# Four quarter-row gathers per expert block, turned by VectorE instead of TensorE

## The diff under test

Each gathered row is now fetched in four quarters of 128 channels (512 bytes), by four indirect transfers, so that the quarter number runs fastest. VectorE transposes squares of 32 x 32 straight from the gathered tile into `xT`; TensorE's four transposes, their PSUM banks and VectorE's copy are gone, and the rows of the gate and up weights are reordered on the host to the channel order that this gives. Token numbers are no longer loaded block by block: eight indirect transfers at the start of the stage bring all of them into one table, which VectorE turns and multiplies by four, and for each block VectorE copies its four columns into a small tile. The routing ends with eight more small matmuls and two copies that make the list of table rows.

```diff
+                pe.wait_ge(blocks_done, 4)
+                for q in range(NB // 32):
+                    last = nc.tensor.matmul(ps_x[:, q:q + 1], lists_f[0:1, q, :, :].rearrange("a g b -> a (g b)"), ones[0:1, 0:1], start=True, stop=True)
+                last.then_inc(map_step, 1)
...
-                link(nc.vector.tensor_scalar(br_f[:, :], br_f[:, :], float(P), None, ALU.mult))
-                nc.vector.scalar_tensor_tensor(blocks.row[:, :], ps_o[0:1, 0:NB], float(CAP), br_f[:, :], ALU.mult, ALU.add).then_inc(map_done, 1)
+                link(nc.vector.scalar_tensor_tensor(br_f[:, :], ps_o[0:1, 0:NB], float(CAP // P), br_f[:, :], ALU.mult, ALU.add))
+                nc.vector.tensor_copy(lists_f[:, :, :, :], br_f[:, :].rearrange("a (q b) -> a q b", b=32).unsqueeze(2).to_broadcast([1, NB // 32, P // 32, 32])).then_inc(blocks_done, 1)
+                dve.wait_ge(map_step, 5)
+                nc.vector.tensor_copy(blocks.lists[:, :], ps_x[:, 0:NB // 32]).then_inc(map_done, 1)
...
-        step(last_turn, s)
+        (closing or step)(last_turn, s)
...
-        ids = [sb(f"ids{s}", [P, 1], i32) for s in range(4)]
-        xg = [sb(f"xg{s}", [P, C]) for s in range(4)]
+        ids = sb("ids", [P, NB // Q, P], i32)
+        rows = sb("rows", [P, NB, QS], i32)
+        quarter = [sb(f"quarter{s}", [P, QS], i32) for s in range(4)]
+        xg = [sb(f"xg{s}", [P, QS, P]) for s in range(4)]
...
-                def load_ids(j, i):
-
-                    s = i % R
-                    row = pool.value_load(blocks.row[0:1, bass.ds(R * j + i, 1)], min_val=0, max_val=SLOTS - P)
-                    wait(pool, x_in[s], 16 * (j + i // R))
-                    settled(pool, passed_pool)
-                    pool.dma_start(ids[s][:, :], ids_d[bass.ds(row, P), :]).then_inc(ids_in[s], 16)
-
                 def fetch(j, s):
 
-                    pool.wait_ge(ids_in[s], 16 * j + 16)
+                    pool.wait_ge(quartered, R * j + s + 1)
                     wait(pool, x_turned, R * j + s - R + 1)
                     settled(pool, passed_pool)
-                    nc.gpsimd.indirect_dma_start(out=xg[s][:, :], out_offset=None, in_=tn_d,
-                                                 in_offset=bass.IndirectOffsetOnAxis(ids[s][:, :], 0)).then_inc(x_in[s], 16)
-
-                def step(j, s):
-                    load_ids(j, s + 2)
-                    fetch(j, s)
+                    for f in range(QS):
+                        nc.gpsimd.indirect_dma_start(out=xg[s][:, f, :], out_offset=None, in_=tn_d.rearrange("n (q c) -> (n q) c", q=QS),
+                                                     in_offset=bass.IndirectOffsetOnAxis(quarter[s][:, f:f + 1], 0)).then_inc(x_in[s], 16)
 
                 last_turn = last_used(pool)
-                load_ids(0, 0)
-                load_ids(0, 1)
+                for q in range(NB // Q):
+                    nc.gpsimd.indirect_dma_start(out=ids[:, q, :], out_offset=None, in_=ids_d.rearrange("(n p) a -> n (p a)", p=P),
+                                                 in_offset=bass.IndirectOffsetOnAxis(blocks.lists[:, q:q + 1], 0)).then_inc(ids_in[min(q, 1)], 16)
                 for s in range(R):
-                    step(0, s)
+                    fetch(0, s)
                 with pool.Fori(1, TURNS - 1) as j:
                     with pool.If(j < last_turn):
                         for s in range(R):
-                            step(j, s)
+                            fetch(j, s)
                 for s in range(R):
-                    if s < R - 2:
-                        load_ids(last_turn, s + 2)
                     fetch(last_turn, s)
 
             @block.tensor
             def _(pe):
                 ident = k_sb[:, K_ID:K_ID + P]
 
-                def turn_x(j, i):
-                    s = i % R
-                    b = R * j + i
-                    pe.wait_ge(x_in[s], 16 * (j + i // R + 1))
-                    wait(pe, x_copied, b - 1)
-                    for c in range(CC):
-                        at = slice(c * P, (c + 1) * P)
-                        last = nc.tensor.transpose(ps_x[i % 2][:, at], xg[s][:, at], ident)
-                    last.then_inc(x_turned, 1)
...
-                    pe.wait_ge(x_copied, b + 1)
+                    pe.wait_ge(x_turned, b + 1)
...
-                    turn_x(0, 0)
                     up(0, 0, expert_of(0), weights(0))
-                    turn_x(0, 1)
...
-                    turn_x(j, s + 1)
...
-                def copy_x(j, i):
-                    dve.wait_ge(x_turned, R * j + i + 1)
-                    nc.vector.tensor_copy(xT[i % 2][:, :], ps_x[i % 2][:, :]).then_inc(x_copied, 1)
+                def quarters(j, i):
+                    b = R * j + i
+                    wait(dve, x_in[i % R], 16 * QS * (j + i // R))
+                    nc.vector.tensor_copy(quarter[i % R][:, :], rows[:, bass.ds(b, 1), :].rearrange("p a f -> p (a f)")).then_inc(quartered, 1)
+
+                def list_rows(n, first, last):
+
+                    dve.wait_ge(ids_in[n], 16 * (last - first))
+                    at = rows[:, first * Q:last * Q, :]
+                    for q in range(first, last):
+                        turned = nc.vector.transpose(rows[:, q * Q:(q + 1) * Q, :].rearrange("p k f -> p f k"), ids[:, q, :].rearrange("p (b f) -> p f b", f=QS))
+                    turned.then_inc(ids_turned, 1)
+                    dve.wait_ge(ids_turned, n + 1)
+                    nc.vector.tensor_scalar(at, at, float(QS), k_sb[:, K_GROUP:K_GROUP + 1], ALU.mult, ALU.add).then_inc(rows_set, 1)
+                    dve.wait_ge(rows_set, n + 1)
+
+                def turn_x(j, i):
+                    b = R * j + i
+                    dve.wait_ge(x_in[i % R], 16 * QS * (j + i // R + 1))
+                    wait(dve, up_done, b - 1)
+                    nc.vector.transpose(xT[i % 2][:, :].rearrange("p (k b f) -> p f k b", f=QS, b=Q),
+                                        xg[i % R][:, :, :].rearrange("p f (k a) -> p f k a", a=Q)).then_inc(x_turned, 1)
 
                 def gated(j, s):
                     dve.wait_ge(silu_done, R * j + s + 1)
                     nc.vector.tensor_tensor(h[s % 2][:, :], sg[s % 2][:, :], ps_u[s % 2][:, F:2 * F], ALU.mult).then_inc(h_done, 1)
 
                 def first():
-                    copy_x(0, 0)
+                    list_rows(0, 0, 1)
+                    for i in range(4):
+                        quarters(0, i)
+                    list_rows(1, 1, NB // Q)
+                    turn_x(0, 0)
+                    turn_x(0, 1)
                     gated(0, 0)
-                    copy_x(0, 1)
+                    quarters(1, 0)
 
                 def step(j, s):
+                    turn_x(j, s + 1)
                     gated(j, s)
-                    copy_x(j, s + 1)
+                    quarters(j + (s + 4) // R, (s + 4) % R)
+
+                def closing(j, s):
+                    turn_x(j, s + 1)
+                    gated(j, s)
 
                 def last(j):
                     gated(j, R - 1)
 
                 nc.vector.memset(zero[:, :], 0.0).then_inc(zero_set, 1)
-                pipeline(dve, R, TURNS, first, step, last, last_turn=last_used(dve))
+                pipeline(dve, R, TURNS, first, step, last, last_turn=last_used(dve), closing=closing)
...
-    wg, wu = (np.asarray(w).transpose(0, 2, 1).reshape(E, CC, P, F) for w in (L0_ffn_w_gate, L0_ffn_w_up))
+    wg, wu = (np.asarray(w).transpose(0, 2, 1).reshape(E, 4, CC, 32, F).transpose(0, 2, 1, 3, 4).reshape(E, CC, P, F) for w in (L0_ffn_w_gate, L0_ffn_w_up))
```

More of the change, by code:

```diff
@@ L46 @@
 ROUND = 12582912.0
-K_ID, K_BEFORE, K_UPTO, K_IOTA, K_P, K_END = 0, 128, 256, 320, 576, 577
+K_ID, K_BEFORE, K_UPTO, K_IOTA, K_P, K_GROUP, K_END = 0, 128, 256, 320, 576, 577, 578
 Q_ROWS, Q_COLS = 8, 16
@@ L438, in attention_and_routing @@
         be_f, br_f, slot_f, turn_f = sb("be_f", [1, NB]), sb("br_f", [1, NB]), sb("slot_f", [1, NB]), sb("turn_f", [1, 1])
+        lists_f = sb("lists_f", [1, NB // 32, P // 32, 32])
         ps_s = [ps(f"ps_s{b}") for b in range(4)]
@@ L879, in __init__, with pipeline @@
         self.slot = sb("block_slot", [1, NB], i32)
-        self.row = sb("block_row", [1, NB], i32)
+        self.lists = sb("block_lists", [P, NB // 32], i32)
         self.first = sb("expert_first", [1, E], i32)
         self.later_turns = sb("later_turns", [1, 1], i32)
-def pipeline(eng, width, count, first, step, last, link=None, links=0, last_turn=None):
+def pipeline(eng, width, count, first, step, last, link=None, links=0, last_turn=None, closing=None):
     first()
@@ L918, in expert_blocks @@
     UP, DOWN = CC * 2 * F, FC * C
+    Q = 32
+    QS = P // Q
     with ExitStack() as ctx:
@@ L931, in expert_blocks @@
         y = [sb(f"y{s}", [P, C]) for s in range(4)]
-        ps_x, ps_u, ps_h, ps_y = [[ps(f"{n}{s}") for s in range(2)] for n in ("ps_x", "ps_u", "ps_h", "ps_y")]
```

(10 more changed lines are left out.)

## What the kernel has to compute

```python
C = max(1, int(N * K * CAP_FACTOR / E))          # N 4096 tokens, K 6, E 64: 768 rows for an expert
expert_in = jnp.zeros((E, C + 1, D), x.dtype).at[se, safe_slot].set(x_flat[st])   # D 512
...
hg = jnp.einsum('ecd,efd->ecf', expert_in, w_gate)      # F 256
hu = jnp.einsum('ecd,efd->ecf', expert_in, w_up)
expert_out = jnp.einsum('ecf,edf->ecd', jax.nn.silu(hg) * hu, w_down)
...
sparse = jax.ops.segment_sum(fg[:, None] * expert_out.reshape(-1, D), dst, num_segments=N + 1)[:N]
return shared_out + sparse.reshape(B, S, D)
```

## Where the time went without the edit

| what | value |
|---|---|
| median of 3 timed runs | 3010.45 us (3008.49 to 3019.69) |
| the profiled execution | 3018.62 us, span 3017.0 us |
| TensorE (PE) busy | 2599.4 us, 86% |
| VectorE (DVE) busy | 1491.8 us, 49% |
| ScalarE (ACT) busy | 815.7 us, 27% |
| GpSimd (POOL) busy | 855.9 us, 28% |
| expert stage: first to last up matmul | 1363.0 to 2628.1 us |
| up matmuls, 1728, in that stage | 782.8 us busy |
| token transposes on TensorE, 864 | 130.1 us busy |
| down matmuls, 864 | 406.6 us busy |

### One profiled run, no edit

The page is one execution under the profiler, slowest core; times in us unless marked ns, Lnnn a source line. Parts: engine busy times, 40 slices in busy tenths (PEclk is TensorE's granted clock), DMA queues, the critical chain, the costliest instruction groups (busy, mean ns, idle before and its releaser), DMA issues. The chain is left out here.

```text
span 3017.0 us, 39507 instructions
## 1 busy us (share of the span) xinstructions
PE 2599.4 (86%) x9723; PEld 1354.2 (45%) x9724; DVE 1491.8 (49%) x2806; ACT 815.7 (27%) x1838; POOL 855.9 (28%) x989
## 2 busy tenths in 40 slices
PE   5588486318988899849999999999999999899998
PEld 3244132105555566524444444444444444344443
DVE  5999989853667666651111111111111111157777
ACT  3333122106444444301222222222222222111111
POOL 3000000001344444552222222222222222045555
PEclk8899798759999988859999999999999999999999
DMA  4033031453333332116654444565345544556665
GB/s 144 11 84 84 13 81 32 87 154 114 115 115 115 115 115 72 50 55 225 221 189 153 153 136 149 174 216 174 132 154 195 193 167 158 202 179 208 210 215 184
DMA packets 174330, 418.05 MB, mean 139 GB/s; under 512 B 33315, under 2 KB 57123, under 8 KB 164516
## 3 DMA queue, kind: packets, MB, share of 16 engines
q1 hardware_dynamic: 92836, 244.75, 25.1%
q0 software_dynamic: 45696, 107.22, 12.3%
q10 hardware_dynamic: 35712, 65.03, 5.6%
HBM read 295.88 MB, written 121.01 MB: 138 GB/s over the span
## 5 line engine op out<-in xcount | busy, mean ns | idle before, releaser
L1043 PE MATMUL ps_u<-w,xT 128*128 x1728 | 782.8, 596 | 1.3 <-DVE xT L1134 1.3
L1138 DVE TENSOR_TENSOR h<-sg,ps_u 128x256 f32<-128x256 f32 x216 | 91.0, 421 | 1046.7 <-ACT sg L1100 1046.7
L231 PE MATMUL ps_q<-xn,wt 128*128 128x512 f32 x768 | 354.4, 624 | 119.0 <-DMA wt<-in_w_qkv 112.7
L1043 PEld LDWEIGHTS ps_u<-w,xT 128*128 128x128 f32 x1728 | 313.2, 191 | 315.6 <-issue 315.2
L342 DVE SCALAR_TENSOR_TENSOR acc<-raw,tp,acc 128x4096 f32<-128x4096 f32 x96 | 430.3, 4485 | 36.4 <-ACT acc L273 33.0
L995 POOL DMA_INDIRECT xg<-tn_d,ids x216 | 216.0, 1000 | 815.4 <-PE ps_x L1027 579.3
L1061 PE MATMUL ps_y<-w,hT 128*128 x864 | 406.6, 593 | 1.5 <-ACT hT L1095 1.5
L231 PEld LDWEIGHTS ps_q<-xn,wt 128*128 128x128 f32 x768 | 153.9, 202 | 312.4 <-issue 190.9
L1199 POOL DMA_INDIRECT got<-rows_d,place x192 | 207.9, 1083 | 204.1 <-DVE place L1330 155.3
L1107 ACT ACTIVATE y<-ps_y 128x512 f32<-128x512 f32 x216 | 129.0, 597 | 387.5 <-PE ps_y L1061 387.5
L835 POOL DMA_INDIRECT ids_d<-token,row_to x192 | 191.4, 997 | 54.8 <-issue 53.8
(11 more groups left out here) (174 smaller groups left out, 3069.3 us busy)
## 6 DMA issues: line engine op xcount, KB each, us to landing
w<-in_experts SPq DMA_DIRECT2D x64, 1536.0 KB, 8.2
rows_d<-y ACTq DMA_DIRECT2D x216, 256.0 KB, 3.1
k<-k_d SPq DMA_DIRECT2D x8, 1792.0 KB, 12.2
v<-v_win SPq DMA_DIRECT2D x64, 220.0 KB
v_win<-tmp SPq DMA_DIRECT2D x128, 88.0 KB
rows_d<-zero SPq DMA_DIRECT2D x10, 1024.0 KB, 4.5
xr<-in_x_tok SPq DMA_DIRECT2D x32, 256.0 KB, 2.7
q<-q_d SPq DMA_DIRECT2D x8, 1024.0 KB, 7.6
```

What stands on the lines that cost most here:

```text
L231: last = nc.tensor.matmul(ps_q[n % 4][:, :], wt[i % W_SLOTS_][:, c, :], xn[:, c, n * CH:(n + 1) * CH], start=c == 0, stop=c == CC - 1)
L1043: last = nc.tensor.matmul(ps_u[s % 2][:, :], xT[s % 2][:, c * P:(c + 1) * P], w[:, bass.ds(slot, 1), c * 2 * F:(c + 1) * 2 * F].rearrange( ...
```

## A guess before measuring

The prediction took TensorE to bound the expert stage before, and GpSimd after the change at about 5.5 us a block. Its terms 3010 - 65 + 9 gave 2954 us; it predicted 2952 us, range 2912 to 3010.

## On the chip

The kernel now needs 2.6% less time.

The changed kernel takes 2926.66 us, the median of 4 runs (2921.24 to 2940.39), against 3009.98 us (3008.49 to 3019.69) for the kernel before: a ratio of 0.9739, 95% interval 0.9709 to 0.9769, or 83 us less. The profiled execution took 2929.36 us, with a span of 2927.5 us against 3017.0 us.

A forecast was written before the change was run, and what follows sets the result against it.

The forecast's parts named there:

- TensorE bounded the expert stage: Expert stage: TensorE has no gap and sets the pace, 5.80 us a block.
- GpSimd would set a new limit of about 5.5 us a block: Expert stage: four indirect transfers a block on GpSimd end just above TensorE's 5.36 us, saving 65 us.
- the main term: Expert stage: four token transposes, 0.44 us a block, come off TensorE; alone this would save 95 us over 216 blocks.
- Contention with VectorE: GpSimd's transfers in the expert stage: 1.27 us beside a busy VectorE against 1.00 us; a little of it was included.
- VectorE's new transpose: Expert stage: replaces VectorE's copy at the same estimated length, 0.68 us, and costs nothing as VectorE is mostly idle.
- DMA: Gather queue: four times the packets, quarter size, 42 ns each, about 1.35 us a block; engines not the limit.
- the start of the stage and the routing: Before the first gather: eight list transfers of 1.3 us, plus more routing steps; about 9 us lost once.

## Looking back

### Why the prediction was right, and which steps of it were not

**The main cause: TensorE bounded the expert stage, and four token transposes per block came off it.** The prediction said that they hold TensorE for 0.44 us of a block of 5.80 us (5.81 us from one down product to the next). Measured: the usual block went from 5.81 to 5.37 us, with TensorE busy 199.95 us in 200 us. With unused transposes put back at their old place and everything else of the change kept, the block took 5.81 us and the kernel 3016.35 us, against 2926.66 us for the change. With the transposes taken off the old kernel, and nothing else of the change (the products then use unturned tokens), the block took 5.37 us and the kernel 2916.79 us, 0.9699 of the kernel before. So the gain is TensorE's time alone.

**The step that failed: that GpSimd would set a new limit of about 5.5 us a block.** The prediction started from 1.00 us for a transfer and 0.30 us to the next, took 1.27 us, read beside a busy VectorE in the last stage, as a partial price, and added something for waits and the loop. That made the forecast 2952 us (its terms, 3010 - 65 + 9, give 2954), where TensorE's pace in the same sum, 3010 - 95 + 9, gives 2924 us. A kernel with a fifth transfer in each block, which makes GpSimd the limit, took 6.25 us a block: 1.25 us a transfer and nothing besides. Four take 5.00 us, under TensorE's 5.37 us; in the changed kernel GpSimd stands idle 0.65 us on average before a block's first transfer, where 0.30 us is the least. With one transfer in place of four the kernel took 0.9731 of the kernel before, against 0.9739, so the four cost nothing measurable. The forecast range, 2912 to 3010 us, held the time because the main term was right; the size was too small, a gain of 58 us forecast and 83 us measured.

**Contention with VectorE was the term that misled.** The 1.27 us come from transfers beside the last stage's `scalar_tensor_tensor`, which adds up gathered rows: 142 such transfers in the kernel before average 1.13 us, up to 1.47 us, and the 50 without it 0.95 us. The expert stage has no such instruction. There 352 transfers beside the VectorE transpose average 946 ns, and the 470 with no VectorE instruction beside them as well. One transfer that began 0.32 us into the wide `tensor_scalar` at the stage's start took 1.18 us. The Trainium skill, page "SBUF — State Buffer", section "Who interferes with whom", says that a VectorE instruction with at most one SBUF input and outside the two-port modes (in which it uses two SBUF ports for one tensor) doesn't hold GpSimd up, and names `tensor_scalar` among those that can enter such a mode. The trace agrees for the transpose, with 0.95 us. For `tensor_scalar` the 1.18 us agree that it can happen, but it isn't the rule: in two of the other kernels a transfer began 0.07 and 0.09 us into the same `tensor_scalar` and took 0.94 us.

**VectorE's new transpose was mis-sized and didn't matter.** It was estimated like the copy it replaces, 0.68 us, and takes 1.10 us. VectorE is busy 57.31 us in 200 us in the stage, and the transpose for a block runs a whole up product ahead of its use, so TensorE waits for it only at the start. The Trainium skill, page "VectorE: DVE Perf Modes", section "The three transpose paths", says that VectorE turns only squares of 32 x 32 and not a whole 128 x 128 tile. The change is built for that: its four gathers put each quarter of the channels on its own 32 partitions, so that turning within 32 partitions is enough. No run here tried another way to do that, or a whole tile on VectorE.

**DMA: right in what it concluded, wrong in how it counted.** The prediction put four times as many packets of a quarter of the size, at an estimated 42 ns each, at about 1.35 us a block on each engine. The trace has 64 packets of 4096 bytes a block before and after and none of 512 bytes, so no run here shows the 42 ns. The gather queue takes 0.89 us a block, where it took 0.91 us. The difference of 0.02 us is less than kernels that gather the same bytes differ among themselves: 0.77 us with only the transposes off, 1.00 us with one transfer of whole rows.

**The start and the end.** The prediction set 9 us for the start of the stage and the routing. The routing cost 0.3 us (from its block-count matmul to the next stage, 19.2 against 18.9 us): in both kernels the next stage starts 8.8 us after the end of GpSimd's last send of token numbers, though in the changed kernel VectorE's added steps end 1.7 us after that send. The first up matmul came 6.1 us later. It didn't see the end: the zero stores for unused blocks are now issued until 3.2 us after the last down matmul starts, and give back 4.2 us. With 88 us gained between first up and last down matmul, the stage's sum is 88 - 6.1 - 4.2 = 78 us. In five kernels the next stage followed the last zero store by 7.5 to 8.0 us (8.6 us in the kernel before); that the stores hold the end is read from this order and wasn't tried by moving them.

**What stays open.** 216 x 0.44 would be 95 us, and 88 us came. The usual distance is 5.37 us, but the mean of 203 distances between 1400 and 2500 us is 5.41 us, and 20 of them are over 5.45 us, up to 6.24 us. What the 203 have over 5.37 us adds up to 7.5 us, about what is missing. In the kernel before only 2 of 204, up to 2590 us, differ from 5.81 us by more than 0.02 us. Longer ones also appear with the old gather (10 of 202, mean 5.39 us) and with one transfer (10 of 203, mean 5.39 us), and hardly with the transposes put back (1 of 188), so they come with TensorE's shorter block; whether the quarters add to them, 20 against 10, one profiled execution of each kernel can't tell. The time is lost between the last down matmul and the next up product. In 19 of the 20 the DMA engines are over 0.9 busy in the microsecond in which the down product ends, which is so in 58 of all 203; in the other two kernels in 10 of 10. With the transposes put back the DMA engines are as busy there in 54 of 188 blocks, and 0.4 us are lost in all. So full DMA engines and a short TensorE block go together with the loss; what ties them isn't shown.

Every kernel also has one distance of 14 to 16 us near the stage's end (16.16 us before, 14.08 us after the change). TensorE stands idle there and the profile names nothing that it waits for, in the kernel before and in the changed one:

```profile
2604.15 0.68 PE L1053 MATMUL ps_h<-k_sb,h 128*128 128x128 f32 x2 [7.23 <-issue]
...
2513.73 0.68 PE L1046 MATMUL ps_h<-k_sb,h 128*128 128x128 f32 x2 [7.00 <-issue]
```

It costs both about the same, and its cause stays open.

### What to carry to other kernels

When one engine is busy all the time in a stage at full clock, price what comes off it by the distance between starts in the timeline, and multiply: 0.44 us, not the 0.60 us that the group shows, was right for pipelined transposes. For the engine that takes the work over, compare its own pace with the new period and take the pace from unhindered rows, best of the same stage; a price read in a stage with other neighbours can turn a clear margin into a limit. When a stage gets faster, look at side work that starts a fixed number of blocks before its end, and at issues placed ahead of the first block: here these two gave back 10 us.

### What the runs showed of the hardware

- GpSimd's time for an indirect transfer of 128 rows doesn't follow the bytes: 946 ns with 512-byte rows and 945 ns with 2 KB rows, with 0.30 us to the next. (In the kernel before, with other tiles, the transfer of 2 KB rows took 1.00 us; the cause of that wasn't tried.) Splitting a gather in four costs four times GpSimd's time, though nothing on the DMA queue (0.89 against 0.91 us a block).
- 128 rows of 512 bytes show in the trace as 16 packets of 4096 bytes, and 128 rows of 2 KB as 64 of them.
- Waits and loop steps of GpSimd hide completely in these 0.30 us: five transfers took 6.25 us a block over 169 blocks, with no distance over 0.31 us between two.
- With GpSimd as the limit TensorE's clock fell too. After TensorE had stood idle for 4.04 us, the granted clock was 0.50, that is 1.2 of 2.4 GHz, between 1609.5 and 1613 us, and matmuls started 0.85 us apart in place of 0.43 us; from 1616 us it was 1.00 again. Between 1500 and 2000 us it was 0.96 on average, where it is 1.00 in the changed kernel.
- VectorE turns 128 x 512 fp32 values in 1.10 us, from SBUF to SBUF with strided output.
